# Two attention layers on one core: stages share SBUF tiles and load each other's first operands, GpSimd makes the first bias tiles during the projection, and the second projection holds two entries of rows

### What is the reference?

```python
h = relu(layernorm(x));  q, k, v = h @ Wq + bq, h @ Wk + bk, h @ Wv + bv
s = q @ k.T / sqrt(32) + beta * adj;  s = where(adj > 0, s, -9e15)
x = x + softmax(s) @ v
h = relu(layernorm(x));  q, k, v = h @ Wq1.T, h @ Wk1.T, h @ Wv1.T + bv1
s = q @ k.T / sqrt(384) + adj           # a row that is all zero gives zeros
x = x + (softmax(s) @ v) @ Wo1.T + bo1
```

### What was edited?

Tiles that neighbouring stages both use (ident, beta, q_st, k_st, bias, mask) are allocated once in `Shared`. A projection's weights, rows and stored parts lie in the side of the bias that is free. The projections load the next attention's first q, k and adj while they run; the attentions load the next stage's first operands in their last groups. In layer 0 all eight first bias tiles are made by GpSimd during the projection, in the same program as its loads of x. The second projection has two entries of x. Its last entry no longer prepares one more. The projection no longer waits for its stores at its end. The flags of `attend_guarded` are reduced to one per partition and read in the attention.

```diff
+class Shared:
+        self.q_st = m.sb("q_st", [P, HG, N], F32R)
+        self.k_st = m.sb("k_st", [P, HG, N], F32R)
+        self.bias = m.sb("bias", [P, 2, NT, N])
+        self.mask = m.sb("mask", [P, 2, N])
...
+def make_bias(nc, pool, shared, b, q):
+    k = b * NT + q
+    into = shared.bias_of(0, b)[:, q]
+    pool.wait_ge(shared.adj_loaded[q], 16 * (b + 1))
+    if k >= 2:
+        pool.wait_ge(shared.bias_ready, k - 1)
+    nc.gpsimd.tensor_scalar(shared.mask[:, k % 2], into, 0.0, MASKED, ALU.is_le, ALU.mult).then_inc(shared.masked, 1)
+    pool.wait_ge(shared.masked, k + 1)
+    nc.gpsimd.tensor_scalar(into, into, 0.0, shared.beta[:, 0:1], ALU.max, ALU.mult).then_inc(shared.scaled, 1)
+    pool.wait_ge(shared.scaled, k + 1)
+    nc.gpsimd.tensor_tensor(into, into, shared.mask[:, k % 2], ALU.add).then_inc(shared.bias_ready, 1)
...
 def project(...):
+            xs = [m.sb("x", [P, NT, D])[:]]                      # layer 0
+            xs = [shared.rows_of(i) for i in range(2)]           # layer 1
...
         def _(sp):
-            with sp.Fori(0, B) as b:
+            for b in range(B):
                 for k in range(QK // 2):
                     (store of q and k parts)
+                if layer == 1 and b == B - 1:
+                    for i in range(2):
+                        sp.wait_ge(qk_stored[i], 16 * (QK // 4 * B + 1))
+                    for j in range(HG):
+                        load_keys(sp, shared, scratch, 0, j)
                 for half in range(2):
+                    if b < CHUNKS:
+                        q = b * 2 + half
+                        sp.dma_start(shared.bias_of(layer, 0)[:, q], adj_in[0, q * P:(q + 1) * P, :]).then_inc(shared.adj_loaded[q], 16)
+                    sp.wait_ge(unit_ready, b * ENTRY_SLOTS + QK + (half + 1) * (NT // 2) + BANKS)
                     (store of this half of v)
+                if layer == 0 and b == B - 2:
+                    (wait for qk_stored, load_queries and load_keys of group 0)
+                if layer == 1 and b == B - 2:
+                    (wait for qk_stored, load_queries of group 0)
-            for i in range(2):
-                sp.wait_ge(qk_stored[i], 16 * (QK // 4 * B + 1))
-                sp.wait_ge(v_stored[i], 16 * (B + 1))
-            if layer == 1:
-                sp.wait_ge(x1_stored, 16 * B)
...
         def _(pool):
-            with pool.Fori(1, B) as b:
-                reload(b, b)
-            reload(B, B - 1)
+            if layer == 0:
+                pool.wait_ge(shared.beta_loaded, 16)
+                for e in range(1, B):
+                    pool.wait_ge(x_free, NT * e)
+                    load_x(e)
+                    if e <= CHUNKS:
+                        for q in (2 * e - 2, 2 * e - 1):
+                            make_bias(nc, pool, shared, 0, q)
+            else:
+                pool.wait_ge(w_low_ready, 3)
+                load_x(1)
+                for i in range(2):
+                    pool.wait_ge(out_stored[i], 16 * (GROUPS * CHUNKS // 2))
+                for e in range(B):
+                    if e + 1 < B:
+                        pool.wait_ge(att_turned, NT * (e + 1))
+                        load_att(e + 1)
+                    store_x1(e)
+                    if e + 2 < B:
+                        pool.wait_ge(x1_stored, 16 * (e + 1))
+                        pool.wait_ge(x_free, NT * (e + 1))
+                        load_x(e + 2)
...
-                        if slot < NT:
-                            look(b + 1, slot)
+                        if slot < NT and not last:
+                            look(b + 1, 1 - i, slot)
...
 def attend(...):
         def _(sp):
-            (loads of q, k, adj, ident, beta)
+            (loads of v only; then sources_free once the projection's stores are done)
...
+                if c == 1 and r == GROUPS - 2:
+                    for i in range(2):
+                        sp.wait_ge(out_stored[i], 16 * (KD * CHUNKS // 2))
+                    sp.wait_ge(negated, (GROUPS - KD) * TILES)
+                    if layer == 0:
+                        load_for_projections()      # att, x, weights of layer 1
+                    else:
+                        load_for_last_products()    # att, x1, wo, bo of finish
...
         def _(dve):
-            (first two bias tiles on ScalarE and VectorE)
+                nc.vector.reduce_max(any_zero[:], maybe_zero[:], axis=mybir.AxisListType.X).then_inc(flagged, 1)
...
+                dve.wait_ge(flags_loaded, 16)
+                nc.vector.reduce_max(shared.decision[:], flags[:], axis=mybir.AxisListType.X).then_inc(shared.decided, 1)
```

More of the change, by code:

```diff
@@ L43 @@
 LEAD = 2
-FIRST_BIAS = 2
 AHEAD = 3
@@ L92, in sem, with __init__, weights, rows_of @@
         return self.sems[-1]
-def project(nc, layer, x_in, ident_in, wq_in, wk_in, wv_in, bq_in, bk_in, bv_in, scratch):
+class Shared:
+    def __init__(self, nc, ctx):
+        m = Mem(nc, ctx, "shared")
+        self.ident = m.sb("ident", [P, P])
+        self.beta = m.sb("beta", [P, 1])
+        self.q_st = m.sb("q_st", [P, HG, N], F32R)
+        self.k_st = m.sb("k_st", [P, HG, N], F32R)
+        self.bias = m.sb("bias", [P, 2, NT, N])
+        self.mask = m.sb("mask", [P, 2, N])
+        self.ident_loaded = m.sem("ident_loaded")
+        self.beta_loaded = m.sem("beta_loaded")
+        self.q_loaded = [m.sem(f"q_loaded{c}") for c in range(CHUNKS)]
+        self.k_loaded = [m.sem(f"k_loaded{j}") for j in range(HG)]
+        self.adj_loaded = [m.sem(f"adj_loaded{q}") for q in range(NT)]
+        self.masked = m.sem("masked")
+        self.scaled = m.sem("scaled")
+        self.bias_ready = m.sem("bias_ready")
+        self.w_loaded = m.sem("w_loaded")
+        self.x_loaded = m.sem("x_loaded")
+        self.att_loaded = m.sem("att_loaded")
+        self.last_w_loaded = m.sem("last_w_loaded")
+        self.last_x_loaded = [m.sem(f"last_x_loaded{i}") for i in range(2)]
+        self.last_att_loaded = [m.sem(f"last_att_loaded{i}") for i in range(2)]
+        self.decided = m.sem("decided")
+        self.decision = m.sb("decision", [1, 1], mybir.dt.int32)
+    def weights(self):
+        return self.spare(0, NT * D, 3 * KD * D).rearrange("p (t c n) -> p t c n", t=3, c=KD)
+    def rows_of(self, i):
+        return self.spare(0, i * NT * D, NT * D).rearrange("p (t d) -> p t d", t=NT)
+    def attended(self):
+        return (self.mask[:].rearrange("p i n -> p (i n)").rearrange("p (s n) -> p s n", n=CHUNK),
+                self.spare(0, NT * D + 3 * KD * D, CHUNKS * CHUNK).rearrange("p (s n) -> p s n", n=CHUNK))
+    def last_rows(self, i):
+        return self.spare(1 - i, 0, NT * D).rearrange("p (t d) -> p t d", t=NT)
+    def last_attended(self, i):
+        return self.spare(1 - i, NT * D, N * KD).rearrange("p (s n) -> p s n", n=CHUNK)
+    def last_weights(self):
+        return self.spare(1, NT * D + N * KD, KD * D).rearrange("p (c n) -> p c n", c=KD)
+    def last_bias(self):
+        return self.spare(1, NT * D + N * KD + KD * D, D)
+    def bias_of(self, layer, b):
+        return self.bias[:, (b + layer) % 2]
+    def spare(self, side, start, size):
+        return self.bias[:, side].rearrange("p t n -> p (t n)")[:, start:start + size]
@@ new lines, in load_queries, with load_keys @@
+def load_queries(sp, shared, scratch, r, c):
+    columns = slice(c * CHUNK, (c + 1) * CHUNK)
+    for row, part in enumerate((0, 0, 1, 1)):
+        sp.dma_start(shared.q_st[row * HD:(row + 1) * HD, :, columns].bitcast(F32),
+                     scratch.q[r, part, :, columns].rearrange("(j f) n -> f j n", j=HG)).then_inc(shared.q_loaded[c], 16)
+def load_keys(sp, shared, scratch, r, j):
+    for row, part in enumerate((0, 1, 0, 1)):
+        sp.dma_start(shared.k_st[row * HD:(row + 1) * HD, j].bitcast(F32), scratch.k[r, part, j * HD:(j + 1) * HD, :]).then_inc(shared.k_loaded[j], 16)
@@ L128, in project @@
         else:
-            att = m.sb("att", [P, KD * CHUNKS, CHUNK])
+            att_pair, att_last = shared.attended()
             att_ps = m.ps("att_ps", [P, 2, HALF])
@@ new lines, in _ @@
+                if layer == 0 and b == B - 2:
+                    for i in range(2):
+                        sp.wait_ge(qk_stored[i], 16 * (QK // 4 + 1))
+                    load_queries(sp, shared, scratch, 0, 0)
+                    for j in range(HG):
+                        load_keys(sp, shared, scratch, 0, j)
+                    for c in range(1, CHUNKS):
+                        load_queries(sp, shared, scratch, 0, c)
+                if layer == 1 and b == B - 2:
+                    for i in range(2):
+                        sp.wait_ge(qk_stored[i], 16 * (QK // 4 + 1))
+                    for c in range(CHUNKS):
+                        load_queries(sp, shared, scratch, 0, c)
@@ L181, in _ @@
         @block.gpsimd
         def _(pool):
[L183 to L199, removed]
@@ L207, in _ @@
                 pool.nop().then_inc(v_stored[i], 16)
```

(130 more changed lines are left out.)

261 lines of the change are left out of this document (126 added, 135 removed).

### Where does the old version spend its time?

The page is one execution under the profiler, slowest core; times in us unless marked ns, Lnnn a source line. Parts: engine busy times, 40 slices in busy tenths (PEclk is TensorE's granted clock), DMA queues, the critical chain, the costliest instruction groups (busy, mean ns, idle before and its releaser), DMA issues. The chain is left out here.

```text
span 3830.5 us, 89262 instructions
## 1 busy us (share of the span) xinstructions
PE 3651.1 (95%) x31752; PEld 2897.4 (76%) x31752; DVE 3190.6 (83%) x5938; ACT 2946.3 (77%) x5392; POOL 715.2 (19%) x291
## 2 busy tenths in 40 slices
PE   7997899999999999999699979999999999999968
PEld 6886677777777777777588867777777777777758
DVE  5665799999999999999566669999999999999955
ACT  3322799999999999999222259999999999999941
POOL 0000672634435261700000000000000000000026
PEclk9998899999999999999799989999999999999989
DMA  5566434343425343432577755343443434343338
GB/s 194 227 236 218 142 114 140 103 139 102 151 87 150 101 141 104 137 102 59 215 268 282 274 187 151 103 140 114 129 139 114 129 107 146 97 146 97 91 126 288
DMA packets 335641, 573.76 MB, mean 150 GB/s; under 512 B 58961, under 2 KB 239089, under 8 KB 335249
## 3 DMA queue, kind: packets, MB, share of 16 engines
q1 hardware_dynamic: 322082, 513.52, 41.8%
q0 software_dynamic: 13168, 55.05, 4.3%
HBM read 391.40 MB, written 176.96 MB: 148 GB/s over the span
## 5 line engine op out<-in xcount | busy, mean ns | idle before, releaser
L648 DVE CUSTOM_DVE_ANT_0 rows_attend<-s_ps_attend,bias_attend 128x1024 f32<-128x1024 f32 x1536 | 1843.6, 1219 | 90.1 <-PE s_ps_attend L722 18.6
L608 ACT ACTIVATE rows_attend<-rows_attend,neg_max_attend 128x1024 f32<-128x1024 f32 x1536 | 1782.0, 1160 | 24.8 <-DVE neg_max_attend L648 24.8
L735 PEld LDWEIGHTS t_ps_attend<-ident_attend,rows_attend 128*128 128x128 f32 x12288 | 1411.6, 141 | 334.6 <-ACT rows_attend L608 157.5
L735 PE MATMUL t_ps_attend<-ident_attend,rows_attend 128*128 128x128 f32 x12288 | 1622.3, 275 | 17.6 <-DVE probs_attend L480 16.1
L480 ACT COPY probs_attend<-t_ps_attend 128x512 f32<-128x512 f32 x1920 | 1118.4, 583 | 139.2 <-PE t_ps_attend L735 138.2
L722 PE MATMUL s_ps_attend<-k_st_attend,q_st_attend 128*128 128x512 f32 x3072 | 1096.3, 438 | 42.4 <-DMA k_st_attend<-k_parts 28.1
L480 DVE COPY probs_attend<-t_ps_attend 128x512 f32<-128x512 f32 x1152 | 792.6, 688 | 135.8 <-PE t_ps_attend L735 135.0
L749 PE MATMUL o_ps_attend<-probs_attend,v_attend 128*32 128x256 f32 x12288 | 742.2, 382 | 1.9 <-DVE out_t_attend L662 1.9
L749 PEld LDWEIGHTS o_ps_attend<-probs_attend,v_attend 128*32 128x32 f32 x12288 | 360.9, 109 | 336.4 <-issue 138.9
L722 PEld LDWEIGHTS s_ps_attend<-k_st_attend,q_st_attend 128*128 128x128 f32 x3072 | 467.8, 192 | 46.1 <-issue 35.4
L362 PE MATMUL unit_ps_project<-h_t_project,w_parts_project 128*128 128x512 f32 x1728 | 423.4, 400 | 0.0
(11 more groups left out here) (46 smaller groups left out, 1366.8 us busy)
## 6 DMA issues: line engine op xcount, KB each, us to landing
q_st_attend<-q_parts SPq DMA_DIRECT2D x768, 128.0 KB, 2.9
k_st_attend<-k_parts SPq DMA_DIRECT2D x768, 128.0 KB, 2.7
bias_attend<-in_adj SPq DMA_DIRECT2D x128, 512.0 KB, 7.2
q_parts<-parts_project SPq DMA_DIRECT2D x48, 1024.0 KB, 3.9
k_parts<-parts_project SPq DMA_DIRECT2D x48, 1024.0 KB, 3.9
x_project<-in_x POOLq DMA_DIRECT2D x18, 1536.0 KB, 7.8
v_rows<-v_out_project SPq DMA_DIRECT2D x32, 768.0 KB, 4.2
v_attend<-v_rows SPq DMA_DIRECT2D x48, 512.0 KB, 3.9
```

The costliest lines, as they stand in the source:

```text
L608: nc.scalar.activation(rows[:, n % 4], rows[:, n % 4], ACT.Exp, bias=neg_max[:, n // TILES % 2, t:t + 1], scale=-1.0, accum_out=row_sums[: ...
L648: nc.vector.tensor_tensor_reduce(out=rows[:, n % 4], in0=s_ps[:, n % 2], in1=bias[:, b % 2, q], scale=-1.0, scalar=BIG, op0=ALU.add, op1=A ...
L735: last = nc.tensor.transpose(t_ps[:, (2 * n + half) % T_BANKS, k * P:(k + 1) * P], rows[:, n % 4, half * HALF + k * P:half * HALF + (k + 1 ...
```

### How fast was the old version?

| what | before |
|---|---|
| median of 3 runs | 3829.86 us (3827.72 to 3835.6) |
| profiled execution, its span | 3832.1 us, 3830.5 us |
| PE / DVE / ACT / POOL busy | 95% / 83% / 77% / 19% |
| first projection, TensorE | about 19.5 to 359 us |
| first attention, TensorE | 370.8 to about 1824.7 us |
| second projection, TensorE | 1844.1 to 2234.4 us |
| second attention, TensorE | 2247.2 to 3678.8 us |
| output products, TensorE | from 3710.6 us |
| one q/k product of 9 matmuls (x512), start to start | 2.4 us |
| one v product of 9 matmuls (x384) with a transpose of h | 1.92 us |
| one bias tile on GpSimd (L580, L582, L584) | 3.64, 3.71 and 2.40 us |
| TensorE busy in 360 to 400, 400 to 440, 440 to 480 us | 17.0, 30.3, 36.0 of 40 us |

### Faster or slower?

About level: a run takes 0.23% more time than it did.

| | before | after |
|---|---|---|
| median | 3830.25 us (3827.61 to 3835.95, 8 runs) | 3838.86 us (3836.92 to 3843.66, 8 runs) |
| ratio, 95% interval | | 1.0023 [1.0012, 1.0034] |
| span of the profiled run | 3830.5 us | 3835.1 us |

The kernel became 8.6 us slower; the interval leaves out 1, but its lower end is under 0.2%, so slower is shown and slower by over 0.2% is not. The two profiled spans differ by 4.6 us, and those can be split by stage. Each stage here runs from the end of TensorE's last matmul of the stage before it to the end of its own last one (the first one runs from the start of the kernel, the last to its end).

The account below looks back on a forecast made before the run. TensorE was taken as busy 95% of the span, so gains lay only at stage boundaries and in the second projection's holes. Gains of 113 us less 28 us lost in the first projection gave 3745 us, 85 less, range 3718 to 3772.

Parts of the forecast that it names:

- Starts of the attentions and early bias: Both attentions: first projected to save 18 us at its start and about 25 us of bias waits; second to save 19 us.
- Start of the second projection: Second projection, before TensorE's first transpose: of 19.45 us idle some 4 remain, saving 15 us.
- The entry prepared for nothing: Unused preparation of one more entry: 16 transposes of h and 8 of att, 0.25 us each, about 6 us saved.
- Late rows in the first projection: First projection: x comes some 15 us late behind bias tiles; 6 us plus 1 to 2 slow clock, four entries, 28 us lost.
- Two entries of x in the second projection: Second projection: two entries of x remove most of 14 us of waits and the slow products behind them; 12 us saved.
- Output products: Kernel's end: of 31.75 us idle, the decision and first splits leave about 14, saving 18 us.
- The other side: Late rows stall engines by 25 us, crowded second-projection DMA queues cancel the boundary gains: 3845 us; slower by over 0.2%, chance 0.02.

### Why was the prediction wrong?

The change was forecast to bring the kernel from 3830 to 3745 us, in a range of 3718 to 3772. It took 3838.9 us, ratio 1.0023 [1.0012, 1.0034] to the kernel before.

**The cause.** The main cause of the outcome is that GpSimd issues the first projection's loads of x and now also makes the bias tiles, in one queue: two tiles, 19.8 us of work, stand ahead of each of four loads. VectorE waited up to 18.6 us for x, where 3.0 us had been the longest. Its instructions that empty the PSUM banks stood behind that wait, and TensorE stood still for about 12.6 us each time, 50.2 us in all. With the same bias tiles made behind the last load of x the kernel took 3783.9 us, 55 us less: the larger part of the loss. Two smaller causes add to it. Loading the attention output beside the store of the summed rows cost 17 us: with the load put after the store the kernel took 3821.8 us. And 32 loads issued in one block by SyncE cost 7 us: issued four at a time, the kernel took 3831.7 us. With all three edits it took 3755.2 us, ratio 0.9805 [0.9788, 0.9823], which lies in the forecast range, but by luck in part: its first projection took 354.4 us where 385 had been counted, and its second 403.5 where 379 had been.

**Starts of the attentions and early bias: right.** The forecast was 43 us less for the first attention (q and k there at once, no waiting for bias tiles) and 19 us less for the second. Measured from the stage before's last matmul to their own, they took 42 and 18 us less, and the idle time before their first products fell from 12.05 to 1.60 us and from 12.72 to 1.68.

**Start of the second projection: right.** Of 19.45 us idle before TensorE's first transpose some 4 were to remain; 3.25 us did. The entry prepared for nothing was counted at 6 us in both projections together: without it, the last 8 row tiles of v took 12.8 us in each, where they had taken 15.4.

**Late rows in the first projection: right in kind, wrong in size.** The forecast saw that x would come late behind the bias tiles and counted 28 us. The waits were 50.2 us, and TensorE's slow clock after them some 5 us more. Three terms of its sum were too kind. It had x come 15 us after the next entry began; it came 19.9 us after (73.17 to 93.03 us). The forecast started the second tile when its adj landed, but that was about 71.4 us, and GpSimd was on the first tile until 75.5. It counted 9.4 us of cover from four PSUM banks, from 2.4 us for a product of q or k. That is the time of such a product in the second projection; in the first, 12 of them take 25.35 us, 2.1 each, and TensorE ran out 8.6 us after the entry began. And after x came another 1.3 us passed until a bank was free, where none were counted: 19.9 - 8.6 + 1.3 = 12.6 us for each of four entries, where 6 had been counted.

**The last entry of the first projection: missed.** The forecast counted what the early loads of q and k save, and nothing for issuing them. SyncE needed 16.5 us for 32 issues, 0.5 us each, and the stores of the finished q and k (the parts) stood behind them. TensorE waited 11.1 us. With the loads issued four at a time this wait was gone, and 12.4 us of the stage; the first attention gave 4.6 us of it back.

**Two entries of x in the second projection: wrong.** The forecast took 12 us off for the waits between entries, as if they came from x. They did not: with two entries of x, and the attention output's load put behind the store of the summed rows, the waits were 13.9 us, as before the change (14.0), though VectorE no longer waited for x. What the trace shows in their place is the stores of k parts, 1 MB each. They free a buffer that ScalarE waits for, and they share the transfer rate with the store of the summed rows: 8.5 us for one store, at 394 GB/s in all. That they make the 14 us is read from the trace; no run took them away. The same view of waits has a line for it that the forecast did not use: ScalarE waited 31.4 us, up to 6.8 us at a time, for these stores.

The change also let the attention output's load of 1.5 MB run beside them, and the forecast put nothing in its sum for that. A k store then took 13.1 us, and TensorE's waits rose from 14.0 to 32.5 us; from v tile to v tile an entry took 49 to 52 us instead of 45 to 48, the last one apart. Put behind the store, the load gave back 18.6 us of these waits and 7.4 us of TensorE's busy time, cost 10.2 us once at the first entry, and left the kernel 17 us faster. So the 41 us by which this stage missed are mostly the 12 us that two entries of x did not bring and some 26 us of transfers run together.

The Trainium skill, DMA: Bandwidth & Descriptors, section "Issuing engines are not separate DMA queues", says that transfers issued by SyncE and by GpSimd end up on the same 16 engines and interleave, and that issuing from several saves sequencer time alone. The trace agrees: SyncE's k stores went from 8.5 to 13.1 us when GpSimd's two loads of the attention output ran beside them.

**Output products: half of the gain.** Of 31.75 us idle 14 were to remain; 22.05 did. In SyncE's queue the small flag transfers now stand ahead of the last divisor's load: SyncE waited 2.6 us for the flags' store and then 3.0 us for the inverse sums that the divisor is made of, and issued the load at 3701.68 us, 7 us after the last matmul. VectorE's division and, behind it, the decision (3705.19 us) wait for it, and the next stage starts 6 us later. This is read from the trace; no run tried another order.

**The other side.** The strongest way to a slower kernel was put as late rows that stall the engines and crowded queues in the second projection, with adj added, ending at 3845 us. The kernel came to 3838.9 us by ways of that kind, which had been given a chance of 0.02 for slower by over 0.2%. But the crowding came from the attention output's load: with adj loaded as in the changed kernel and only that load moved, the longer waits were gone. And the block of issues in SyncE's queue stood in neither account. What was missing was to follow one entry through each of the three queues and to give the sizes room.

### What carries over to other kernels?

Before work or transfers are moved to an engine that seems idle, look at what else its queue does and what waits behind it: GpSimd was 19% busy, and 20 us of work in front of one load cost TensorE 12.6 us each time. Moving a load earlier is free only if the transfer rate and the issuing queue have room at that moment. A buffer's second copy helps only if its load was what ended the wait, so follow the wait to its own end first.

### What did the runs show of the hardware that was not expected?

- SyncE took about 0.5 us to issue one load of 128 KB in this kernel (16 in 8.27 us); the block of 32 was 16.5 us in which nothing else of its queue left.
- With its transfers overlapping, the second projection moved 394 GB/s before and 412 GB/s after. More transfers at once raised the rate by 5% and made each one longer, a 1 MB store by half (8.5 to 13.1 us).
- GpSimd's element work held up one of VectorE's instructions, the normalisation of 128 x 384 rows: 0.47 us alone, and with the bias tiles made behind the last load of x, 1.03, 0.47, 0.58, 1.27 and 1.63 us for the five between 302.9 and 313 us. Its instructions that read PSUM (0.55 and 0.75 us) stayed as they were, and three others of these normalisations beside bias tiles took 0.47 or 0.48 us; what makes the difference stays open. TensorE waited 1.4 us for h in three times, and with the other two edits the last entry took 42.1 us, where it took 40.3 with only the loads spread and the bias tiles made earlier. Four lines with the tiles made last:

```profile
304.81 0.47 DVE L407 TENSOR_SCALAR h_project<-x_project,moments_project,rstd_project 128x384 f32<-128x384 f32 x1
...
306.44 3.71 POOL L164 TENSOR_SCALAR bias_shared<-bias_shared,beta_shared 128x1024 f32<-128x1024 f32 x1
309.08 1.27 DVE L407 TENSOR_SCALAR h_project<-x_project,moments_project,rstd_project 128x384 f32<-128x384 f32 x1
...
311.20 1.63 DVE L407 TENSOR_SCALAR h_project<-x_project,moments_project,rstd_project 128x384 f32<-128x384 f32 x1
```

- After each 12.6 us wait TensorE's clock was lower for a while: from 94 to 97 us the granted clock was 0.50 (1.2 GHz), and from 100 us it was 1.00 again (2.4 GHz). Over 80 to 120 us it was 0.83, and 1.00 before the change. TensorE was busy 5.8 us longer in this stage than with the bias tiles made last, for the same products; that is about what the stage lost beyond the waits.
